# Two token halves on five engines: the order in which each engine takes turns between them, redone

## The chip, the cores and the metric

The kernel runs on all 8 cores of one Trainium2 chip. Each core has its own share of the batch and no core talks to another. The metric is the device time of the slowest core, in microseconds (us). A run's time is compared by the median of several.

## What is computed

The input x has 32 sequences of 256 tokens with 256 features, and each sequence has a context of 77 tokens. Two layers follow one another. The first is cross attention (16 heads of 16) and a quantized feed-forward layer; the second is cross attention and a mixture of 16 experts, of which 4 are chosen per token, with one shared expert.

```
x = x + attention(layernorm(x), ctx)                      # layer 0
xq = round(layernorm(x) * 127 / rowmax) ...               # activations to 8 bits
h  = xq @ ternary(w1).T                                   # 256 -> 1024
h  = silu(depthwise_conv1d(h) + b)                        # 3 taps along the tokens
x  = x + round(h * 127 / rowmax) @ ternary(w2).T * scale
x = x + attention(layernorm(x), ctx)                      # layer 1
s  = sigmoid(layernorm(x) @ gate_w.T)                     # 16 experts, 4 groups, best 2 groups, best 4
x  = x + sum_e s_e * (silu(h @ w1_e) * (h @ w3_e)) @ w2_e + shared expert
```

## The kernel before, in words

A core has 4 sequences, 1024 tokens. It treats them as two **streams** of 512 tokens, stream 0 and stream 1, that compute the same things on different tokens. A stream's tiles carry its number: `bank_A0` is PSUM bank A of stream 0, `arena1` the working memory of stream 1. Each stream has four PSUM banks of its own, A to D.

The work of a stream is one list of **steps**, made by `stream_steps`: layernorm (`ln`), keys and values, transposes (`xT`), query projection (`q`, two halves), then the attention of 4 tiles of 128 tokens. Each tile has three score chunks (`sc`), three groups of transposes of the probabilities (`pt`) and three of the products with the values (`av`), then the output projection (`oT`, `wo`). The feed-forward layer has 8 blocks of 128 hidden features (`ffh`). For each block TensorE makes the block (L674), ScalarE the centre and left taps (L795, L802), VectorE the right tap (L973, L977), GpSimd adds the left tap of even blocks, ScalarE applies SiLU (L809), TensorE transposes the block (L684) and VectorE takes the maxima (L984). From the maxima comes one scale per token (`mx`), which TensorE broadcasts (`sbc`, L659). VectorE then scales and rounds the eight blocks (`q2`, L1204 and L1215, the *pairs* of the text below), and TensorE multiplies by the second weight (`w2`, L697, 4 times 8 bf16 matmuls: the first 8 take the blocks as they become ready). VectorE adds the result to x (L1222) and takes its statistics (L954 to L965); GpSimd makes the reciprocal root; ScalarE normalizes (L838).

After the second attention comes the router (`mT`, `gate`, `gateT`, then some 13 small VectorE steps, `cT`), whose weights go to DRAM and come back broadcast to all partitions. Then 17 experts: `h1` and `h3` on TensorE (L733, 6 matmuls each), SiLU on ScalarE (L919), the routing weight on GpSimd (L1359), the product on VectorE (L1263), its rounding to two parts on ScalarE (L928) and GpSimd (L1365), and `y` on TensorE (L747, 12 matmuls). The weights of each expert are loaded per stream by SyncE (`load`) and split into two parts by ScalarE (L899) and VectorE (L1239) (`split`).

**What sets the order.** Every engine has a program for each stream, a generator that stops at a `yield` ahead of each piece of its work. `merge` runs the two programs by a written table, one string of digits for each engine: each digit says from which stream the engine takes its next piece (a *turn*).

```python
for g in TURNS[engine]:
    next(programs[int(g)], None)
```

Within a stream the order is that of its steps, always; the table decides only how the two are interleaved on that engine. Engines wait for one another by semaphores, which are attached to the pieces: whatever the table, an instruction waits for its data and for its buffer, and all that stands behind it on its engine waits too. The table of before has some digits more than there are pieces for VectorE, ScalarE and GpSimd; they do nothing.

ScalarE evaluates exp in the attention, SiLU in the feed-forward layer and in the experts, and tanh in the router. Where a function is not in the table that is loaded, the build puts a table load ahead of it.

## Time and profile before

| | us |
|---|---|
| median of 3 runs | 368.82 |
| lowest and highest of the runs | 368.63, 382.79 |
| span of the profiled execution, slowest core | 366.4 |
| spans of the 8 cores | 364.3 to 366.4 |
| TensorE busy | 332.2 |
| VectorE busy | 226.4 |
| ScalarE busy | 177.7 |
| GpSimd busy | 165.8 |

The span runs from the first instruction to the last on the slowest core, in one execution taken by the profiler, for which no other time than the span is listed. The runs' median is 368.82 - 366.4 = 2.4 us above it: that much lies around the span. TensorE is busy in 91% of it. The matmuls are pipelined and the ends of their bars are modelled, so the starts of two rows tell more than their lengths.

### The profile page before, as it was taken

Reading aid. Unit: us, or ns where it says so; the run is one execution under the profiler, and the core shown is the slowest. Engines: PE = TensorE matmul, PEld = TensorE weight load, DVE = VectorE, ACT = ScalarE, POOL = GpSimd, SP = SyncE. Lnnn points to the kernel's source line nnn. Section 1 sums busy time; section 2 is a strip of 40 time slices with the busy share of each in tenths; the row PEclk is TensorE's granted clock in tenths of the full one; section 3 lists DMA queues with packets and bytes.
Section 4 is the critical chain, followed back from the end, with each engine's and each line's share of the span. In section 5 each row is a group of like instructions: output and inputs, shape, how many; then the busy total and the mean of one; then the engine's idle time right before and its main releaser. Section 6 shows DMA issues by size and latency. Waiting matters only on the chain.

```text
span 366.4 us, 5288 instructions; the slowest of 8 cores (364.3 to 366.4 us)
## 1 busy us (share of the span) xinstructions
PE 332.2 (91%) x1924; PEld 269.7 (74%) x1924; DVE 226.4 (62%) x493; ACT 177.7 (48%) x304; POOL 165.8 (45%) x130
## 2 busy tenths in 40 slices
PE   0899999998678577999999989999999999999996
PEld 0745888987455364566888866888988988889885
DVE  1507988577998996984977675446245434444333
ACT  1363456264877423375575654544345354443540
POOL 0388029811356236014000112567596568396781
PEclk9999999999999876999999999999999999999999
DMA  7997100011281000000014103342547774438203
GB/s 134 217 213 148 28 3 0 2 17 19 25 224 46 2 0 0 2 10 36 0 43 131 43 2 117 56 151 102 185 149 178 136 216 137 111 97 176 70 0 116
DMA packets 33445, 30.60 MB, mean 83 GB/s; under 512 B 22354, under 2 KB 25452, under 8 KB 33420
## 3 DMA queue, kind: packets, MB, share of 16 engines
q1 hardware_dynamic: 31620, 27.32, 30.0%
q10 hardware_dynamic: 1800, 2.94, 3.3%
q8 instruction: 16, 0.26, 0.3%
q14 instruction: 9, 0.07, 0.1%
HBM read 28.51 MB, written 1.74 MB: 83 GB/s over the span
## 4 chain that ended last, share of the span: by engine, by line
PE 55%; DVE 9%; ACT 4%; issue 1%; POOL 1%; POOLq 0%; DVEq 0%; ACTq 0%
PE bank_A L733 13%; PE bank_B L733 12%; PE bank_C L747 7%; PE bank_D L747 6%; PE bank_D L620 4%; PE bank_C L606 2%; DVE arena L1204 2%; PE bank_A L593 2%; PE bank_B L593 2%; PE bank_B L646 1%; ACT xn L838 1%; DVE am_block L984 1%; DVE arena L1215 1%; PE bank_A L697 1%; PE bank_B L674 1%; DVE arena L977 1%
## 5 line engine op out<-in xcount | busy, mean ns | idle before, releaser
L1239 DVE TENSOR_TENSOR w_lo<-raw_w,w_hi 128x768 fp32r<-128x768 f32 x34 | 40.9, 1213 | 33.6 <-ACT w_hi L899 33.6
L1359 POOL TENSOR_TENSOR arena<-arena 128x512 f32<-128x512 f32 x32 | 46.1, 1449 | 28.1 <-ACT arena L919 18.9
L1365 POOL TENSOR_TENSOR u_lo<-arena,u_hi 128x512 fp32r<-128x512 f32 x34 | 45.8, 1349 | 24.9 <-ACT u_hi L928 24.9
L928 ACT ACTIVATE u_hi<-arena 128x512 fp32r<-128x512 f32 x34 | 21.3, 631 | 65.5 <-DVE arena L1263 59.0
L1288 POOL TENSOR_TENSOR rstd<-var_eps,neg_half 128x4 f32<-128x4 f32 x8 | 8.1, 1018 | 96.0 <-DVE var_eps L965 96.0
L1263 DVE TENSOR_TENSOR arena<-arena,bank_B 128x512 f32<-128x512 f32 x34 | 23.0, 685 | 44.8 <-POOL arena L1359 42.6
L769 ACT ACTIVATE arena<-bank_C 128x512 f32<-128x512 f32 (+2 forms) x50 | 25.8, 525 | 40.3 <-PE bank_C L606 35.9
L620 PEld LDWEIGHTS bank_D<-vals,arena 128*128 128x128 f32 (+1 forms) x320 | 39.0, 192 | 2.1 <-issue 1.7
L620 PE MATMUL bank_D<-vals,arena 128*128 128x51 f32 (+3 forms) x320 | 39.1, 269 | 0.0
L899 ACT ACTIVATE w_hi<-raw_w 128x768 fp32r<-128x768 f32 x34 | 27.9, 834 | 0.5 <-PE bank_D L747 0.5
L733 PE MATMUL bank_A<-xmT_hi,w_hi 128*128 128x512 f32 x68 | 27.1, 399 | 0.3 <-ACT arena L919 0.3
L733 PE MATMUL bank_A<-xmT_hi,w_lo 128*128 128x512 f32 x68 | 26.7, 393 | 0.0
L733 PE MATMUL bank_B<-xmT_hi,w_hi 128*128 128x512 f32 x68 | 26.5, 390 | 0.0
L733 PE MATMUL bank_A<-xmT_lo,w_hi 128*128 128x512 f32 x68 | 26.5, 390 | 0.0
L733 PE MATMUL bank_B<-xmT_hi,w_lo 128*128 128x512 f32 x68 | 26.5, 389 | 0.0
L733 PE MATMUL bank_B<-xmT_lo,w_hi 128*128 128x512 f32 x68 | 26.5, 389 | 0.0
L606 PEld LDWEIGHTS bank_C<-ident,arena 128*128 128x128 f32 (+1 forms) x160 | 19.0, 141 | 9.9 <-ACT arena L769 3.0
L606 PE MATMUL bank_C<-ident,arena 128*128 128x128 f32 (+1 forms) x160 | 25.0, 277 | 0.4 <-ACT arena L786 0.3
L786 ACT ACTIVATE arena<-arena 128x924 f32<-128x924 f32 (+1 forms) x32 | 21.5, 710 | 7.3 <-DVE arena L1112 7.3
L919 ACT ACTIVATE arena<-bank_A 128x512 f32<-128x512 f32 x34 | 19.4, 587 | 9.7 <-PE bank_A L733 9.5
L1106 DVE TENSOR_REDUCE mx<-bank_A 128x6 f32<-128x462 f32 (+1 forms) x24 | 13.7, 574 | 15.8 <-PE bank_A L593 15.6
L593 PE MATMUL bank_B<-arena 128*128 128x308 f32 (+2 forms) x64 | 21.2, 435 | 0.6 <-DVE arena L1112 0.6
(172 smaller groups left out, 824.1 us busy)
## 6 DMA issues: line engine op xcount, KB each, us to landing
raw_w<-in_moe_w SPq DMA_DIRECT2D x34, 384.0 KB, 4.5
arena<-comb_rows SPq DMA_DIRECT2D x16, 512.0 KB, 6.5
raw_w<-in_ff_w ACTq DMA_DIRECT2D x4, 512.0 KB, 7.7
att_w<-in_att_w SPq DMA_DIRECT2D x6, 256.0 KB, 5.6
xin<-in_x SPq DMA_DIRECT2D x4, 256.0 KB, 7.6
out<-xr SPq DMA_DIRECT2D x4, 256.0 KB, 2.5
v_rows_scratch<-v_keys SPq DMA_DIRECT2D x4, 154.0 KB
v_rows<-v_rows_scratch SPq DMA_DIRECT2D x8, 72.0 KB, 3.2
```

What stands on the lines that cost most here:

```text
L593: mm = nc.tensor.matmul(bank[b][:, (lo - h0) * CTX:(hi - h0) * CTX], st.qT[:, o, t * P:(t + 1) * P], st.kblk[:, seq, o, lo - 8 * o:hi - 8 ...
L606: mm = nc.tensor.transpose(bank["C"][0:n, j * P:(j + 1) * P], st.prob[:, t % 2, r:r + n], ident[:])
L620: mm = nc.tensor.matmul(bank["D"][:, lo * VW:(hi + 1) * VW], st.probT[0:n, i, :], st.vals[0:n, t // (T // NB), c, 0:hi - lo + 1, :].rearra ...
L733: mm = nc.tensor.matmul(bank[b][:], w[:, k, :], x[:, k, :], start=j == 0, stop=j == 3 * KD - 1)
L747: mm = nc.tensor.matmul(st.yb[t // 2][:, t % 2 * D:(t % 2 + 1) * D], u[:, n % 2, t * P:(t + 1) * P], st.w2(w, n), start=n == 0 and j == 0 ...
L769: return nc.scalar.activation(out, src, func, **kw).then_inc(st.bank_free[b], 1)
L786: nc.scalar.activation(part, part, ACT.Exp, scale=HD ** -0.5).then_inc(st.p_ready, 1)
L899: nc.scalar.activation(st.w_hi[:, n % SPLIT_SLOTS, :], st.raw[:, n % RAW_SLOTS, :], ACT.Copy).then_inc(st.hi_ready, 1)
L1239: nc.vector.tensor_tensor(st.w_lo[:, n % SPLIT_SLOTS, :], st.raw[:, n % RAW_SLOTS, :], st.w_hi[:, n % SPLIT_SLOTS, :].bitcast(F32), ALU.su ...
L1263: nc.vector.tensor_tensor(st.m_t[:, n % 2, :], st.m_silu[:, n % 2, :], bank["B"][:], ALU.mult).then_inc(bank_free["B"], 1)
L1359: nc.gpsimd.tensor_tensor(st.m_silu[:, n % 2, :], st.m_silu[:, n % 2, :], st.comb_b[:, c % 2, j, :], ALU.mult).then_inc(st.u_ready, 1)
L1365: nc.gpsimd.tensor_tensor(st.u_lo[:, n % 2, :], st.m_t[:, n % 2, :], st.u_hi[:, n % 2, :].bitcast(F32), ALU.subtract).then_inc(st.ulo_read ...
```

## The change

Only the five strings of `TURNS` are new. One line of the file is gone, so a line number of the changed file is one less (L697 is L696 there). Cut to its core:

```diff
 TURNS = {
-    "sp": "01010001110011001001100101010010000101010001111011111010011",
+    "sp": "01010001100001110001000001100110111011001100010101111110011",
...
-    "pool": "0101100010000000010010000001111100111100100100100101001101101010000100100001001010111110110111100101"
-           "0110110000100111111",
+    "pool": "0101010110000000000010000011010101111000100001000000101011010101101011100011010101010110101110010111"
+           "0101111",
```

The changed strings take stream 0 further ahead of stream 1 from the feed-forward layer on. By the steps behind the digits: on TensorE, the transposes of stream 0 for the router stand at turn 208 in place of 231, its first expert (`h1`) at 219 in place of 236. In the last eleven turns of TensorE the order is as before.

What this does at three places follows, in the order of the built program. In the names the last digit is the stream (in `xsT_hi1_55` the one ahead of the underscore, in `inv21` the last).

TensorE, from the feed-forward layer to the second attention. Before, from the transposes of stream 1's block 4 on:

```order
L684 MATMUL bank_C1<-ident,arena1 128x128 x4
L674 MATMUL bank_B1<-xsT_hi1_55,w_hi1 128x512
L674 MATMUL bank_B1<-xsT_lo1_56,w_hi1 128x512
L674 MATMUL bank_B1<-xsT_hi1_55,w_hi1 128x512
L674 MATMUL bank_B1<-xsT_lo1_56,w_hi1 128x512
L697 MATMUL bank_A0<-ff_w2,arena0 128x256 x16
L684 MATMUL bank_D1<-ident,arena1 128x128 x4
L697 MATMUL bank_B0<-ff_w2,arena0 128x256 x16
L684 MATMUL bank_C1<-ident,arena1 128x128 x4
L684 MATMUL bank_D1<-ident,arena1 128x128 x4
L510 MATMUL bank_A0<-ident,xn0 128x128
L510 MATMUL bank_B0<-ident,xn0 128x128
```

Now, from the transposes of stream 1's block 1 on:

```order
L683 MATMUL bank_D1<-ident,arena1 128x128 x4
L673 MATMUL bank_A1<-xsT_hi1_55,w_hi1 128x512
L673 MATMUL bank_A1<-xsT_lo1_56,w_hi1 128x512
L673 MATMUL bank_A1<-xsT_hi1_55,w_hi1 128x512
L673 MATMUL bank_A1<-xsT_lo1_56,w_hi1 128x512
L696 MATMUL bank_A0<-ff_w2,arena0 128x256 x16
L696 MATMUL bank_B0<-ff_w2,arena0 128x256 x16
L683 MATMUL bank_C1<-ident,arena1 128x128 x4
L673 MATMUL bank_B1<-xsT_hi1_55,w_hi1 128x512
L673 MATMUL bank_B1<-xsT_lo1_56,w_hi1 128x512
L673 MATMUL bank_B1<-xsT_hi1_55,w_hi1 128x512
L673 MATMUL bank_B1<-xsT_lo1_56,w_hi1 128x512
```

The second-layer matmuls of stream 0 (`bank_A0`, `bank_B0` from `ff_w2`) stand behind stream 1's block 7 before, and behind its block 4 now, and the two groups follow one another.

ScalarE, at the same place. Before, from stream 1's taps of block 6 on:

```order
L795 ACTIVATE arena1<-bank_A1,conv_b,conv_w 128x512
L802 ACTIVATE arena1<-bank_A1,conv_w 128x2x255
L809 ACTIVATE arena1<-arena1 128x512
L795 ACTIVATE arena1<-bank_B1,conv_b,conv_w 128x512
L809 ACTIVATE arena1<-arena1 128x512 x2
L838 ACTIVATE xn0<-xr0,shift0,rstd0 128x256 x4
L769 ACTIVATE arena0<-bank_A0 128x512
L769 ACTIVATE arena0<-bank_B0 128x512
L769 ACTIVATE arena0<-bank_D0,att_bcol 128x512
L769 ACTIVATE arena0<-bank_C0,att_bcol 128x512
L786 ACT_TABLE_LOAD
```

Now, from the same taps on (L794 is the centre tap, L801 the left one):

```order
L794 ACTIVATE arena1<-bank_A1,conv_b,conv_w 128x512
L801 ACTIVATE arena1<-bank_A1,conv_w 128x2x255
L837 ACTIVATE xn0<-xr0,shift0,rstd0 128x256 x4
L808 ACTIVATE arena1<-arena1 128x512
L768 ACTIVATE arena0<-bank_A0 128x512
L768 ACTIVATE arena0<-bank_B0 128x512
L794 ACTIVATE arena1<-bank_B1,conv_b,conv_w 128x512
L808 ACTIVATE arena1<-arena1 128x512
L768 ACTIVATE arena0<-bank_D0,att_bcol 128x512
L808 ACTIVATE arena1<-arena1 128x512
L768 ACTIVATE arena0<-bank_C0,att_bcol 128x512
L785 ACT_TABLE_LOAD
```

The normalization of stream 0 (`xn0`) and the copies of its transposes (`arena0` from `bank_A0`, `bank_B0`) stand ahead of the taps of stream 1's block 7 (`arena1` from `bank_B1`) now, and behind them before.

ScalarE, from the router to the first experts of stream 0. Before, from the read of the router's scores of stream 0 on:

```order
L769 ACTIVATE arena0<-bank_C0 16x512
L838 ACTIVATE xn1<-xr1,shift1,rstd1 128x256 x4
L919 ACT_TABLE_LOAD
L919 ACTIVATE arena0<-bank_A0 128x512
L904 ACTIVATE xmT_hi1_57<-bank_A1 128x512
L904 ACTIVATE xmT_hi1_57<-bank_B1 128x512
L928 ACTIVATE u_hi0_53<-arena0 128x512
L769 ACTIVATE arena0<-bank_D0 16x512
L769 ACTIVATE arena1<-bank_C1 16x512
L919 ACTIVATE arena1<-bank_A1 128x512
```

Now, from the read of the transposed probabilities behind the router's scores on:

```order
L768 ACTIVATE arena1<-bank_C1 128x512
L918 ACT_TABLE_LOAD
L918 ACTIVATE arena0<-bank_A0 128x512
L768 ACTIVATE arena1<-bank_C1 128x512
L768 ACTIVATE arena1<-bank_C1 128x256
L785 ACT_TABLE_LOAD
L785 ACTIVATE arena1<-arena1 128x924
L785 ACTIVATE arena1<-arena1 128x308
L927 ACTIVATE u_hi0_53<-arena0 128x512
L768 ACTIVATE arena0<-bank_D0 16x512
L898 ACTIVATE w_hi1<-raw_w 128x768
L918 ACT_TABLE_LOAD
L918 ACTIVATE arena0<-bank_A0 128x512
```

The first two SiLUs of stream 0's experts (L918, `arena0` from `bank_A0`) now have the exp of stream 1's last tile (L785, `arena1`) between them, and three table loads stand where one stood.

## Rows read from the trace of the kernel before

**Rows 1.** The page: its first line, and TensorE's busy tenths in 40 slices.

```profile
span 366.4 us, 5288 instructions; the slowest of 8 cores (364.3 to 366.4 us)
...
PE   0899999998678577999999989999999999999996
```

**Rows 2.** Busy time by stretches: stretch, length, engines, granted clock, DMA share, GB/s.

```profile
120.00:140.00 20.00, 11.91 (x64) 8.77 (x63) 18.88 (x45) 6.34 (x11) 7.19 (x7) 0.81 0.00 1
...
200.00:220.00 20.00, 18.39 (x119) 14.82 (x117) 13.08 (x54) 12.83 (x23) 2.42 (x4) 1.00 0.08 22
220.00:240.00 20.00, 19.46 (x101) 15.38 (x100) 9.20 (x31) 8.68 (x16) 7.67 (x6) 1.00 0.44 116
...
280.00:300.00 20.00, 20.00 (x118) 17.72 (x117) 7.33 (x9) 8.26 (x14) 13.61 (x11) 1.00 0.72 180
```

**Rows 3.** Waits of TensorE: us in total, times, longest.

```profile
PE bank_B L674 <- DVE arena L977: 3.8, 3, 2.9
PE bank_A L510 <- ACT xn L838: 3.2, 1, 3.2
```

**Rows 4.** Waits of VectorE from 115 to 165 us.

```profile
DVE arena L1204 <- PE bank_D L659: 3.4, 1, 3.4
DVE gate_lo L1237 <- ACT gate_hi L890: 1.0, 1, 1.0
DVE xr L1222 <- PE bank_A L697: 0.6, 1, 0.6
DVE w_lo L1239 <- ACT w_hi L899: 0.5, 1, 0.5
DVE xr L1222 <- PE bank_B L697: 0.3, 1, 0.3
```

**Rows 5.** TensorE in order of time: start, length, line, operation.

```profile
128.21 3.64 PE L697 MATMUL bank_A<-ff_w,arena 128*128 128x256 bf16 x16
...
132.44 1.91 PE L697 MATMUL bank_B<-ff_w,arena 128*128 128x256 bf16 x16
...
166.79 1.93 PE L574 MATMUL bank_D<-arena,att_w 128*128 128x512 f32 x4
```

**Rows 6.** VectorE in order of time.

```profile
117.44 1.28 DVE L1204 TENSOR_TENSOR arena<-arena,bank_D 128x512 f32<-128x512 f32 x2
...
147.05 0.68 DVE L1204 TENSOR_TENSOR arena<-arena,bank_D 128x512 f32<-128x512 f32 x1
...
147.99 0.68 DVE L1204 TENSOR_TENSOR arena<-arena,bank_D 128x512 f32<-128x512 f32 x1
...
163.58 0.42 DVE L1123 TENSOR_TENSOR xn<-bank_D,rsum 128x256 f32<-128x256 f32 x1
```

**Rows 7.** Busy time in stretches of 2 us, columns as in rows 2.

```profile
126.00:128.00 2.00, 1.67 (x4) 1.16 (x4) 2.00 (x5) 0.63 (x1) 0.00 (x0) 0.50 0.03 8
...
138.00:140.00 2.00, 0.17 (x1) 0.20 (x2) 1.79 (x6) 0.92 (x2) 1.92 (x3) 0.80 0.00 0
```

**Rows 8.** ScalarE in order of time, idle time ahead in brackets.

```profile
128.44 0.78 ACT L795 ACTIVATE arena<-bank_B,conv_b,conv_w 128x512 f32<-128x512 f32 x1 [1.50 <-PE bank_B L674]
131.44 0.63 ACT L809 ACTIVATE arena<-arena 128x512 f32<-128x512 f32 x1 [2.22 <-POOL arena L1350]
...
139.08 2.08 ACT L838 ACTIVATE xn<-xr,shift,rstd 128x256 f32<-128x256 f32 x4 [5.00 <-POOL shift L1290]
141.73 0.60 ACT L769 ACTIVATE arena<-bank_A 128x512 f32<-128x512 f32 x1 [0.57 <-PE bank_A L510]
...
153.60 1.28 ACT L786 ACT_TABLE_LOAD   x1 [4.56 <-DVE arena L1112]
...
218.39 1.28 ACT L919 ACT_TABLE_LOAD   x1
219.68 0.60 ACT L919 ACTIVATE arena<-bank_A 128x512 f32<-128x512 f32 x1
```

**Rows 9.** The page's DMA issues: count, KB each, us to landing.

```profile
raw_w<-in_moe_w SPq DMA_DIRECT2D x34, 384.0 KB, 4.5
```

More of the change, by code:

```diff
@@ L134 @@
 TURNS = {
-    "sp": "01010001110011001001100101010010000101010001111011111010011",
-    "pe": "0010110011001100110000000011010011111100000000011101111000000100101000000110100110111011111111101100"
-           "1100000001000010011011011111111001001101000011010100000000000100010101001001010000110111111011010011"
-           "1111100100011111011100111111111011000010010111010100010110010101010010111110000100100010010001000001"
-           "0110101011101110111110111110001001111110011",
-    "act": "0000111010110010001010111000001110110000100001011111011011000100001000010000001101101111111111111000"
-           "1000000000010101100100001101100111100011111100111011111110100101001101100010010010101000111000111110"
-           "0001100001001000000011001101011010111011111111111010000110011000001101011101111011",
@@ L143 @@
-    "dve": "0001110100010110100101000100100010010001010100001101000000110101010101010000011010001101000001011010"
-           "0011110001111111100010010000010000011000010000111001110100100000100000001111010010110011111111111111"
-           "1111111011000101001100100100000000001010101000110110101111011011011111010110011111101100011110111100"
-           "0000000000001111111111111110001001010010111000011100001000000111110011111110110100101110000000010011"
-           "01001011110101011101010111101100101",
@@ L148 @@
-    "pool": "0101100010000000010010000001111100111100100100100101001101101010000100100001001010111110110111100101"
-           "0110110000100111111",
+    "sp": "01010001100001110001000001100110111011001100010101111110011",
+    "pe": "0001010101011001101001110000001011011010001001000100010010111001010101000010110100101101111111101100"
+           "1100000100001001001010111000011111011010100100000011011000000001000100010010100100001000010001101011"
+           "0111111101111011011011011101100111011110010110000100010011100110110010101011100111010110111001100010"
+           "0111011011011001010111011000111101111110011",
@@ new lines @@
+    "act": "0000011011101010101100001011010000010101010101001111101011000100100000100010000100111111111101001110"
+           "1100000000001011000100100000001101010111110101111010111100101111001000010010001000101101001110011100"
+           "01110111110100011010100110011011010111010100110101110111011111",
+    "dve": "0000111100001001110101000110001000000110001010100100011000001101010101001001001110100100001010110000"
+           "0011110001111110110101000010000010000001000100110000000000000000011010100001111111111111111010001010"
+           "1111111111111110001001101110000000000000001010101010011010001111000011111110111101000110010100100010"
+           "0111011011011110001000111111111101111010011010111011001100011011001101101100110111101110011",
```

## The prediction

> **What bounds the kernel now.** I began with the page: the span is 366.4 us, and TensorE's digits for its 40 slices are 9 but for the first two, the last, and slices 10 to 16 [rows 1]. The busy time by stretches puts numbers to the two kinds of stage [rows 2]. In the experts (from about 225 us on) TensorE has 20.00 of 20 us, and its work there is fixed, so nothing is to be had but a stall. At 120 to 140 us it has 11.91, and VectorE 18.88: there the quantized feed-forward layers of both streams pass through VectorE. So the end time is TensorE's work plus its idle time, and the idle time that an order can remove lies mainly at 80 to 160 us. Next, TensorE's waits: 3.8 us on the convolution outputs (L674) and 3.2 us on the layernorm of stream 0 ahead of its second attention (L510) [rows 3]. Last, VectorE's own waits at 115 to 165 us: 3.4 + 1.0 + 0.6 + 0.5 + 0.3 = 5.8 us, the 3.4 for the matmul that broadcasts stream 1's scales [rows 4]. In the other 44 of the 50 us it works, and needs these in any order. That is the figure to keep: a new order gains at most 5.8 us there.
>
> **Checkpoints.** I wrote the steps behind the digits of both tables in a row. The sets of steps agree, whatever their order, after TensorE's turn 87, 165 and 291 and after VectorE's turn 146 and 230. Before turn 87 both streams are in the first attention; turn 165 is the first half of stream 1's query projection for the second attention, which starts at 166.79 us now [rows 5]; 291 is amid the experts. VectorE's turn 230 ends with the row at 163.58 us [rows 6]. Between checkpoints only waits, and the matmul clock, can differ, so the sum has a term for each piece.
>
> **Term A, up to turn 87: -0.3 us.** Stream 0's transposes and query projection go ahead of stream 1's. Stream 1's transposes, which follow their layernorm tile by tile, then find all tiles ready, but the query projections wait for ScalarE's copies, which stand behind stream 1's layernorm. From 18 to 82 us TensorE's digits are all 9 [rows 1], so there is little to win. Bounds: -1.5 (all small waits gone) to +1.5 (as much put back).
>
> **Term B, to turn 165: -1.0 us.** This is where stream 0 is led ahead. (1) VectorE does stream 0's eight scale-and-round pairs in one piece. Before, the first began at 117.44, behind a convolution step of stream 1 (0.7) that now comes later: 116.8. A pair takes 147.99 - 147.05 = 0.94 us, so they end at 116.8 + 8 x 0.94 = 124.3 [rows 6]. (2) While they run, TensorE has one bf16 matmul per 0.94 us. Before, its clock fell in a stretch with 0.17 us of work in 2, and the matmuls at 126 us, behind a pause, ran at clock 0.50 [rows 7]: I take that again. Then 8 + 16 second-layer matmuls remain. Sixteen took 3.64 us at the lower level and 1.91 at full clock [rows 5], so 24 take 5.2 us, and are done at 129.5. (3) VectorE waits for them twice (0.7 + 0.7 us) and has stream 0's layernorm statistics done at about 131.7, so that its normalization, begun at 139.08 before [rows 8], could begin at about 133: six microseconds of lead. (4) Here the gain goes. ScalarE has, in this order, stream 1's taps of block 6 (to 134.4), the normalization of stream 0 (2.08, to 136.5), a SiLU (0.63), two copies of the transposes (0.60 each, overlapping to 1.1) and only then the centre tap of block 7 (0.78): 139.0 [rows 8]. VectorE is through with what does not need them at 135.8 and waits 3.2 us. (5) It waits 1.1 us more for stream 1's last transposes, which TensorE has behind the query projection of stream 0. (6) Stream 1's pairs no longer wait 3.4 us: VectorE has scores of stream 0 to do until the scales are broadcast. So the waits are 0.7 + 0.7 + 3.2 + 1.1 + about 0.5 (splitting weights) = 6.2 in place of 5.8; with a little more work of stream 0 done early, turn 230 ends at 163.7 against 164.0. (7) TensorE is then 1.0 us nearer to turn 165, as it has one transpose group more behind it and stream 1's transposes follow sooner: 165.8 against 166.8. Bounds: -5.8 (VectorE never waits) to +1.6 (rival 1).
>
> **Term C, to turn 291: +1.6 us.** Stream 0's router and first experts now run beside stream 1's attention. Before, TensorE was idle in 20.00 - 18.39 = 1.6 us of the handover and in 0.5 right after it [rows 2], 2.1 in all. The change says that no instruction is added, but ScalarE's order now goes SiLU, exp, SiLU, and two more table loads appear in the built program. Each is 1.28 us and runs only once its first user's wait is over: the load at 153.60 follows 4.56 us of waiting for that user's data, and the activation after the load at 218.39 starts at 219.68, at its end [rows 8]. Following the order there: the exp of stream 1's last tile is ready 1.2 us after TensorE wants it; stream 0's second SiLU holds the copy that the output projection needs by 1.4 us; and about 0.5 us each for the router's result and for the layernorm with its residuals, with 0.1 left over, make 3.7. 3.7 - 2.1 = +1.6. Bounds: -2.1 (nothing waits) to +3.2 (the loads wholly exposed and each small wait doubled). The routing weights' way through memory is covered: 11 us of matmuls stand between their transposes and the first expert output that needs them. So is SyncE's queue, where stream 1's first expert weights now stand behind three loads of stream 0 that wait for its splits: a load lands in 4.5 us [rows 9], and over 10 us of attention follow before they are split.
>
> In the skill, the page ScalarE: Activation LUTs, section What ACT_TABLE_LOAD costs, puts a switch at 1283 ns for the load and some 1380 ns of drain, 2.66 us together, and its rules say to finish one set of functions before switching. The trace agrees with the load, and shows no drain behind or ahead of it [rows 8]. By the page (the Trainium skill) term C would be some 2.8 us larger, an estimate from its figure; by the rows it stays.
>
> **Term D, the rest: 0.** TensorE is full there now [rows 2]; both tables end with the same eleven turns, and between 291 and them an expert of one stream has 5 us of matmuls to cover a chain of about 3.
>
> **The sum.** -0.3 - 1.0 + 1.6 + 0 = +0.3. The profiled span becomes 366.4 + 0.3 = 366.7 us; the runs' median of 368.82 is 2.4 us over that span, so I predict 369.1 us. For this kernel 2% is 7.4 us, about what a measurement can tell from no change.
>
> **The rivals.**
> 1. Slower: the matmul clock falls a second time. While VectorE makes stream 1's eight pairs (147 to 155 us), TensorE is behind stream 1's second layer with one matmul per 0.94 us, having done stream 0's early scores. If the clock is at its lower level (0.50, that is 1.2 GHz) at 155 us, the 8 + 16 matmuls take 5.2 us in place of 2.7, and stream 0's values behind them come later; turn 165 comes at 168.4, 2.6 us later: 371.7 us. It decides at whether TensorE is idle enough from 147 to 154 us; the nearest rows [rows 7] are about as idle.
> 2. Faster: ScalarE's detour of step 4 is covered, and the first clock fall doesn't happen, so VectorE waits for nothing up to turn 230. Then term B is -5.8 and the sum -4.5: 364.3 us. For it: the clock rows show a fall only after a fuller pause. Against it: the order of ScalarE's instructions is fixed, and 3.6 us of them stand between the lead and VectorE's next work.
> 3. Much faster: rival 2, and nothing waits in term C either: -0.3 - 5.8 - 2.1 = -8.2, 360.6 us. That is nearly the ceiling.
> 4. The lead does nothing: both orders fill the same two bounds and terms B and C are both 0: 368.5 us. It can't be told from my forecast by the time, only by the waits.
>
> **How the numbers follow.** Forecast 369.1: 0.38, by itself 367 to 371. Rival 1: 0.22. Rival 2: 0.17. Rival 3: 0.10. Rival 4: 0.08. A stall that I missed (a queue order that holds an expert chain, say 8 us or more): 0.05. Range: from between rivals 2 and 3 to 2 us above rival 1, 361.5 to 373.5 us, which leaves out rival 3's lower half and the missed stall. Faster by over 2% (below 361.4): rival 3 and a tail of rival 2, 0.12. Slower by over 2%: 0.05. Within 2%: 0.83.
>
> **What would show it.** Stream 0's second-layer matmuls (L696 in the changed file) end near 129.5 us; VectorE waits some 3 us for ScalarE near 136 to 139 us and no more 3.4 us for the broadcast; six table loads in place of four; waits of TensorE on ScalarE at about 205 to 225 us; stream 1's query projection near 165.8 us. I am wrong if VectorE has less than 3 us of waits between 115 and 165 us, if TensorE shows over 3 us of waits after 240 us, or if the clock's low stretches are much shorter or longer than now (two of about 6 us each).

## The result, and the profile after

The changed kernel takes 384.8 us (median of 4 runs, 384.49 to 410.09), the kernel before 369.17 us beside it. Some executions of any kernel here run in a slower state at a lower granted clock, as the one of 410.09 us did, and ratios are of the others alone. The ratio is 1.0431, with a 95% interval of 1.0405 to 1.0457. By the medians the changed kernel is slower by 15.6 us, and it lies 11 us above the upper end of my range.

The page of the changed kernel: its first line, and the busy tenths of TensorE and VectorE in 40 slices.

```profile
span 382.4 us, 5290 instructions; the slowest of 8 cores (376.2 to 382.4 us)
...
PE   0998999998677489699999989999899999799996
...
DVE  2326978666998995985767826571436534533333
```

The span is 382.4 us against 366.4 [rows 1]. The two new instructions are ScalarE's table loads. TensorE's digits fall to 4 in the feed-forward layers, where 5 was the lowest, and a 6, an 8 and a 7 stand further on where there were 9s, the 7 among the last experts. Next, busy time by stretches, in the columns of [rows 2]:

```profile
120.00:140.00 20.00, 14.19 (x69) 9.91 (x69) 18.17 (x37) 5.18 (x8) 11.36 (x9) 0.77 0.00 1
200.00:220.00 20.00, 18.91 (x120) 14.40 (x119) 15.57 (x54) 13.69 (x24) 1.86 (x2) 1.00 0.13 40
...
280.00:300.00 20.00, 19.75 (x116) 17.21 (x115) 7.90 (x8) 8.66 (x14) 14.58 (x11) 1.00 0.69 158
320.00:340.00 20.00, 17.50 (x91) 14.69 (x90) 8.09 (x8) 7.92 (x13) 12.79 (x10) 0.91 0.76 201
```

VectorE is as full at 120 to 140 us as before (18.17 against 18.88), and GpSimd, the fifth engine in the row, now works 11.36 us beside it where it worked 7.19. TensorE's waits, as in [rows 3]:

```profile
PE bank_A L696 <- DVE arena L1214: 6.7, 8, 1.1
PE bank_C L683 <- ACT arena L808: 2.7, 2, 2.1
PE bank_C L605 <- ACT arena L785: 2.6, 2, 1.7
PE bank_A L509 <- DVE xn L1163: 2.3, 3, 1.0
PE bank_A L732 <- DVE w_lo L1238: 2.3, 1, 2.3
PE bank_D L658 <- DVE inv L1194: 2.2, 1, 2.2
```

**Where the time went.** I counted TensorE's matmuls turn by turn on all eight cores of both traces and took the start of the turns at my checkpoints. In medians over the cores, from the first matmul to turn 87 it takes 71.8 us instead of 69.2 (+2.6); from 87 to 165 92.4 instead of 87.3 (+5.0); from 165 to 291 126.4 instead of 123.4 (+3.0); from 291 to the end 76.3 instead of 72.8 (+3.5). These are my terms A to D, which I had at -0.3, -1.0, +1.6 and 0. All four are worse than forecast. The cores do not stall in quite the same places, so these medians add to 14.1 us, where the medians of the eight spans lie 15.4 us apart and the slowest cores 16.0.

**VectorE in the feed-forward layer.** The rows that answer to [rows 6]: VectorE from 121 us on, in order of time.

```profile
121.47 1.28 DVE L1203 TENSOR_TENSOR arena<-arena,bank_D 128x512 f32<-128x512 f32 x2 [0.92 <-PE bank_D L658]
122.67 1.26 DVE L1214 TENSOR_SCALAR arena<-arena 128x512 bf16<-128x512 f32 x1
123.85 0.67 DVE L1203 TENSOR_TENSOR arena<-arena,bank_D 128x512 f32<-128x512 f32 x1
124.45 0.90 DVE L1214 TENSOR_SCALAR arena<-arena 128x512 bf16<-128x512 f32 x1
125.26 0.68 DVE L1203 TENSOR_TENSOR arena<-arena,bank_D 128x512 f32<-128x512 f32 x1
125.86 0.89 DVE L1214 TENSOR_SCALAR arena<-arena 128x512 bf16<-128x512 f32 x1
126.67 0.67 DVE L1203 TENSOR_TENSOR arena<-arena,bank_D 128x512 f32<-128x512 f32 x1
```

And GpSimd in the same stretch:

```profile
121.24 2.40 POOL L1318 TENSOR_TENSOR arena<-kT,headmask 128x616 f32<-128x616 f32 x2
123.60 2.87 POOL L1330 TENSOR_TENSOR vals<-v_rows,rowmask 128x640 f32<-128x640 f32 x2
126.43 2.76 POOL L1318 TENSOR_TENSOR arena<-kT,headmask 128x616 f32<-128x616 f32 x2
```

A pair of scaling (L1203) and rounding (L1214) now takes 125.26 - 123.85 = 1.41 us, not the 0.94 of [rows 6]. The scaling, which reads the PSUM bank, is as long as ever (0.67). The rounding, from SBUF to SBUF, takes 0.89 to 1.26 us. GpSimd has six operations in a row here, about 1.4 us each, so they end near 123.6, 125.0, 126.4 and 127.8. The roundings end at 123.93, 125.35 and 126.75: each about 0.3 us after a GpSimd operation has ended, so VectorE waits in mid-order for GpSimd, with no semaphore between them (this is read from the times alone; two experiments below test it). Over all cores, 38 of the 128 roundings of this kernel run wholly beside GpSimd, at a median of 0.89 us, and 82 away from it, at 0.42; in the kernel before none is wholly beside it.

The Trainium skill, SBUF — State Buffer, section Who interferes with whom, states such a rule: VectorE and GpSimd share a pair of ports that one instruction holds to its end, a `tensor_scalar` in a two-port fast mode needs it, as does an instruction with two SBUF inputs against a GpSimd instruction that reads SBUF, and one with a single SBUF input outside those modes does not. The trace agrees on all three forms: 0.42 to 0.89 for the rounding, 0.96 to 1.42 in median for the difference `w_lo<-raw_w,w_hi` (two SBUF inputs), 0.68 beside GpSimd and away from it for the scaling.

**The last experts.** VectorE, GpSimd, then TensorE near 325 us:

```profile
325.52 3.87 DVE L1238 TENSOR_TENSOR w_lo<-raw_w,w_hi 128x768 fp32r<-128x768 f32 x2 [2.69 <-ACT w_hi L898]
```

```profile
324.10 2.54 POOL L1364 TENSOR_TENSOR u_lo<-arena,u_hi 128x512 fp32r<-128x512 f32 x2 [1.99 <-ACT u_hi L927]
326.60 1.98 POOL L1358 TENSOR_TENSOR arena<-arena 128x512 f32<-128x512 f32 x1
```

```profile
329.45 0.50 PE L732 MATMUL bank_A<-xmT_hi,w_hi 128*128 128x512 f32 x1 [2.30 <-DVE w_lo L1238]
```

In the new order the two streams' steps stand in pairs on each engine. Two low-weight differences follow one another on VectorE (3.87 us for both) while GpSimd works from 324.10 to 328.58, and TensorE needs the second. In the stretches of 2 us that follow, TensorE's granted clock is at the lower level for most of the time:

```profile
330.00:332.00 2.00, 2.00 (x7) 1.56 (x6) 0.00 (x0) 1.85 (x3) 0.72 (x1) 0.60 0.56 89
332.00:334.00 2.00, 2.00 (x7) 1.57 (x6) 0.00 (x0) 0.00 (x0) 1.79 (x2) 0.54 1.16 230
```

That is so on half of the cores. On cores 1 to 4 the wait is 2.0 to 2.1 us, the clock stays at 1.00 behind it, and the turns from 291 on take 75.6 us, 2.9 more than before. Core 0 has the same wait of 2.0 us, its clock falls to 0.60 and 0.54, and the turns take 76.9 us. On cores 5 to 7, with a wait of 2.3 us and the lower clock, they take 77.6 to 78.0.

### The profile page after: what moved, and what is told of

Read it like the earlier page. It is cut to its first block, busy times and chain, and to the rows that moved or that the text cites. A ratio compares the mean times of both kernels' runs of the same rounds, so it can differ in the third digit from the quotient of the medians.

```text
span 382.4 us, 5290 instructions; the slowest of 8 cores (376.2 to 382.4 us)
## 1 busy us (share of the span) xinstructions
PE 340.5 (89%) x1924; PEld 273.6 (72%) x1924; DVE 232.4 (61%) x493; ACT 179.4 (47%) x306; POOL 169.9 (44%) x130
## 4 chain that ended last, share of the span: by engine, by line
PE 51%; DVE 22%; POOL 8%; ACT 8%; DMA 6%; issue 4%; ACTq 1%; DVEq 0%; POOLq 0%
PE bank_A L732 7%; PE bank_B L732 7%; PE bank_D L619 6%; POOL arena L1358 4%; PE bank_C L746 4%; PE bank_D L746 4%; PE bank_B L645 3%; DMA arena<-comb_rows 3%; POOL u_lo L1364 3%; PE bank_B L592 3%; PE bank_C L605 3%; ACT xn L837 3%; DMA att_w<-in_att_w 3%; DVE arena L1203 3%; PE bank_A L592 3%
## 5 line engine op out<-in xcount | busy, mean ns | idle before, releaser
L1364 POOL TENSOR_TENSOR u_lo<-arena,u_hi 128x512 fp32r<-128x512 f32 x34 | 46.9, 1386 | 52.2 <-ACT u_hi L927 52.2
L1238 DVE TENSOR_TENSOR w_lo<-raw_w,w_hi 128x768 fp32r<-128x768 f32 x34 | 42.4, 1258 | 33.3 <-ACT w_hi L898 33.2
L1358 POOL TENSOR_TENSOR arena<-arena 128x512 f32<-128x512 f32 x32 | 47.3, 1487 | 22.8 <-ACT arena L918 14.9
L1287 POOL TENSOR_TENSOR rstd<-var_eps,neg_half 128x4 f32<-128x4 f32 x8 | 9.4, 1177 | 87.6 <-DVE var_eps L964 87.6
L732 PE MATMUL bank_B<-xmT_hi,w_hi 128*128 128x512 f32 x68 | 27.4, 403 | 0.0
L785 ACT ACTIVATE arena<-arena 128x924 f32<-128x924 f32 (+1 forms) x32 | 22.0, 714 | 8.9 <-DVE arena L1111 8.9
L918 ACT ACTIVATE arena<-bank_A 128x512 f32<-128x512 f32 x34 | 19.6, 588 | 9.2 <-PE bank_A L732 9.0
L592 PE MATMUL bank_A<-arena 128*128 128x308 f32 (+2 forms) x64 | 21.3, 438 | 1.9 <-ACT arena L768 1.7
```

The costliest lines, as they stand in the source:

```text
L592: mm = nc.tensor.matmul(bank[b][:, (lo - h0) * CTX:(hi - h0) * CTX], st.qT[:, o, t * P:(t + 1) * P], st.kblk[:, seq, o, lo - 8 * o:hi - 8 ...
L732: mm = nc.tensor.matmul(bank[b][:], w[:, k, :], x[:, k, :], start=j == 0, stop=j == 3 * KD - 1)
L785: nc.scalar.activation(part, part, ACT.Exp, scale=HD ** -0.5).then_inc(st.p_ready, 1)
L1238: nc.vector.tensor_tensor(st.w_lo[:, n % SPLIT_SLOTS, :], st.raw[:, n % RAW_SLOTS, :], st.w_hi[:, n % SPLIT_SLOTS, :].bitcast(F32), ALU.su ...
L1358: nc.gpsimd.tensor_tensor(st.m_silu[:, n % 2, :], st.m_silu[:, n % 2, :], st.comb_b[:, c % 2, j, :], ALU.mult).then_inc(st.u_ready, 1)
L1364: nc.gpsimd.tensor_tensor(st.u_lo[:, n % 2, :], st.m_t[:, n % 2, :], st.u_hi[:, n % 2, :].bitcast(F32), ALU.subtract).then_inc(st.ulo_read ...
```

## The experiments

At certain turns the sets of steps done so far are equal in both orders, so the strings can be cut there and joined crosswise. I chose three cuts: TensorE turns 97, 165 and 291 (VectorE 106, 230, 356; ScalarE 59, 116, 216; GpSimd 26, 37, 74; SyncE 9, 9, 36). In the diffs below a step is written stream:step, as `1:ffh.2`, and only the strings change unless code is shown. Times against before are the ratio of the interleaved runs times 368.3 us, about the median of the kernel before in these rounds (368.0 to 369.5), which makes the changed kernel +15.9 us; lengths of stretches are medians over the eight cores of a profiled execution.

### One stretch at a time

```diff
 e1_first    turns of every engine up to cut 1 from the new strings, the rest old
 e1_ffn      cut 1 to cut 2 new, the rest old
 e1_second   cut 2 to cut 3 new, the rest old
 e1_last     from cut 3 on new, the rest old
```

> The new order up to the end of the first attention (TensorE turn 97, VectorE 106, ScalarE 59, GpSimd 26, SyncE 9), the old one after it. In the changed kernel TensorE begins turn 97 3.6 us later than before. Theory 'local' (each stretch pays for its own order, nothing is handed on or won back): 372.8 us, +3.6. Rival 'handed on' (the loss of each stretch depends on the order of the stretch after or before it, so a piece alone gives little): within 1 us of before, or, if the old order behind it absorbs the late start, under +1.

> The new order only between those turns and TensorE turn 165 (VectorE 230, ScalarE 116, GpSimd 37): the feed-forward layer. Theory 'local': 373.5 us, +4.4, with the pairs of rounding on VectorE at 1.35 us or more while GpSimd works, and TensorE's clock under full speed in 120 to 140 and 160 to 180 us. Rival 'handed on': under +1. Theory 'order' of the prediction's rival (VectorE packed, no cost): -1 to 0.

> The new order only between TensorE turn 165 and 291 (VectorE 230 to 356, ScalarE 116 to 216, GpSimd 37 to 74, SyncE 9 to 36): second attention, routing and the first half of the experts. Theory 'local': +3.2, so 372.4 us, of which two ScalarE table loads are 2.6 us busy and at most that on the path. Rival 'handed on': under +1.

> The new order only after TensorE turn 291 (VectorE 356, ScalarE 216, GpSimd 74, SyncE 36): the last experts. The changed kernel loses 4.9 us there, 2.3 of them at one wait of TensorE for VectorE's w_lo. Theory 'local': 374.1 us, +4.9, and that wait is in the trace again. Rival 'handed on' (VectorE and GpSimd collide there only because of how far stream 1 has come): under +1, no wait over 1 us for w_lo.

| new stretch | ratio (95%) | us | length of that stretch, before → now |
|---|---|---|---|
| first attention | 1.0101 (1.0077 to 1.0125) | +3.7 | 77.5 → 81.1 |
| feed-forward | 1.0125 (1.0109 to 1.0141) | +4.6 | 79.0 → 83.4 |
| second attention, first experts | 1.0110 (1.0082 to 1.0137) | +4.0 | 123.4 → 127.1 |
| last experts | 1.0044 (1.0030 to 1.0058) | +1.6 | 72.8 → 74.5 |

The losses are local: outside its own stretch each of these kernels is within 0.5 us of the old lengths. They add to 13.9 of the 15.9 us. The last stretch was forecast at +4.9 and missed: it keeps only half of its loss (1.7 against 3.5 us by the lengths), and its wait for low weights is 1.05 us instead of 2.0 to 2.3. What the stretches ahead hand over makes that collision worse.

### Is it VectorE beside GpSimd, or the order?

In the feed-forward stretch, VectorE from stream 0's first convolution step to its turn 230 takes 75.3 us in `e1_ffn` against 71.4 before. Idle time is 0.6 of that difference (7.5 against 6.9 us). The roundings are 2.6 us longer in sum, and a step of the first quantization (L1164, also a `tensor_scalar` from SBUF to SBUF) 0.8; one operation that was beside GpSimd before (L1195) is 0.9 shorter. Two kernels move only GpSimd's two key-block products of stream 0, away from the roundings in the new order and beside them in the old:

```diff
 e2_gpsimd_apart, from e1_ffn, GpSimd:
-1:ffh.0 1:ffh.2 0:kblk 1:vmask 0:kblk 1:ffh.4
+1:ffh.0 0:kblk 0:kblk 1:ffh.2 1:vmask 1:ffh.4
 e2_gpsimd_beside, from the kernel before, GpSimd:
-0:kblk 1:ffh.0 1:ffh.2 1:vmask 1:ffh.4 1:ffh.6 0:kblk
+1:ffh.0 1:ffh.2 1:vmask 1:ffh.4 0:kblk 0:kblk 1:ffh.6
```

> The new order in the feed-forward layer alone (+4.6 us over before), with GpSimd's two key-block products of stream 0 moved from behind stream 1's value mask into the 5 us in which GpSimd waits just before. VectorE's and everybody else's order is untouched. Theory 'beside' (an operation of VectorE that reads and writes SBUF alone takes about twice its time while GpSimd works): five of the six roundings at 0.84 to 1.26 us fall back to 0.42, VectorE is 2.2 to 2.6 us earlier, the loss falls to +2.0 to +2.5 (370.2 us). Rival 'order' (VectorE would wait later anyway, or the scores come late for another reason): the roundings are short again and the time stays within 0.5 us of 372.7.

> The kernel before with one change: the same two products of GpSimd moved behind stream 1's fifth convolution block, so that they run beside VectorE's first roundings (from about 122 us) instead of at 109 and 131. Theory 'beside': four or five roundings take 0.85 us instead of 0.42, +1.8 to +2.2 us in all (370.0 us). Rival 'order': the old order hides it in VectorE's wait of 3.4 us for stream 1's broadcast, and the time is that of before within 0.5 us.

Beside: ratio 1.0037 (1.0022 to 1.0052), +1.4 us where 1.8 to 2.2 was forecast, and the stretch is 80.8 us long against 79.0, +1.8. VectorE's rows:

```profile
121.66 0.42 DVE L1215 TENSOR_SCALAR arena<-arena 128x512 bf16<-128x512 f32 x1
...
123.25 1.37 DVE L1215 TENSOR_SCALAR arena<-arena 128x512 bf16<-128x512 f32 x1
124.54 0.67 DVE L1204 TENSOR_TENSOR arena<-arena,bank_D 128x512 f32<-128x512 f32 x1
125.14 0.83 DVE L1215 TENSOR_SCALAR arena<-arena 128x512 bf16<-128x512 f32 x1
```

GpSimd beside them, and TensorE's wait for the convolution that is queued behind:

```profile
121.65 5.40 POOL L1319 TENSOR_TENSOR arena<-kT,headmask 128x616 f32<-128x616 f32 x4
```

```profile
PE bank_B L674 <- DVE arena L977: 5.1, 3, 4.2
```

Only two roundings fall fully beside, fewer than I had counted, but the whole 1.3 us that they lose arrives at TensorE: its longest wait goes from 2.9 [rows 3] to 4.2. Nothing hides it, so the theory of the order falls here. Apart: ratio 1.0084 (1.0058 to 1.0111), +3.1 us in place of +4.6. The roundings' excess falls from 2.6 to under 1 us, VectorE's stretch from 75.3 to 73.3, TensorE's from 83.4 to 82.1. I had expected to win 2.1 to 2.6 us and got 1.5: VectorE is 2 us earlier, but of that 0.7 us is lost again before TensorE's turn 165, in waits of the second attention's start. So of the feed-forward's +4.6 us, 1.5 are shown to be these two products; another part of the same kind (L1164, 0.8 us longer) was not tried alone, and the cause of the other 3.1 us is not shown by an experiment.

### Table loads

```diff
-ACT.Silu
+ACT.Tanh if (n, st.g) == (0, 0) else ACT.Silu
```

This is made from `e1_second`; it computes tanh where stream 0's first expert calls for SiLU.

> The new order in the second stretch alone (+4.0 us), with tanh in place of SiLU for stream 0's first expert, so that its output is not SiLU's there; two of ScalarE's table loads (before that activation and before stream 1's last exponential) are gone, nothing else moves. Theory 'loads' (term C of the prediction): TensorE's waits of 0.97 and 0.72 us behind ScalarE go, 1.7 us are won: 370.3 us. Rival 'crowding' (stream 1's attention and stream 0's experts are interleaved so finely that TensorE waits for single tiles, and stream 1's first expert waits for its combine rows): at most 0.7 us are won.

Ratio 1.0072 (1.0050 to 1.0095), +2.6 us where `e1_second` has +4.0; the stretch is 125.0 us instead of 127.1. The waits of 0.97 us behind the exponential and 0.72 us ahead of the output projection are gone; one of 0.6 us for that projection is left. The theory of the loads holds: two loads of 1.28 us cost 1.4 to 2.1 us. The rest of the loss (1.6 us by the lengths, 2.6 by the runs) is not theirs. In the changed kernel's trace one new wait remains: GpSimd waits for the rows of the routing weights that come back from memory, and TensorE waits 1.0 us for what follows (0.3 to 1.5 us on the cores that I looked at, and nothing for it in the kernel before):

```profile
267.52 1.29 POOL L1358 TENSOR_TENSOR arena<-arena 128x512 f32<-128x512 f32 x1 [4.95 <-DMA arena<-comb_rows]
268.77 1.27 POOL L1364 TENSOR_TENSOR u_lo<-arena,u_hi 128x512 fp32r<-128x512 f32 x1
```

But old waits of the handover are gone in exchange. In medians over the cores TensorE's waits in this stretch come to 2.0 us before and to 1.6 without the loads, so they do not make up what is left. Without the waits, TensorE's starts lie 1.9 us further apart in sum. I take these for gaps ahead of single matmuls that the modelled bars cover (a bar of 0.39 us where the next start is 0.23 us on hides up to 0.16). That was not tried.

### The pair of low weights

```diff
 e3_last_mended, from e1_last:
 ScalarE  -0:u.12 1:u.8 1:split.10 0:split.14   +1:u.8 1:split.10 0:u.12 0:split.14
 VectorE  -0:split.14 1:split.10                +1:split.10 0:split.14
 e3_two_mended: the changed kernel with both of these and the GpSimd order of e2_gpsimd_apart
```

> The new order in the last experts alone (+1.6 us), with two swaps: on ScalarE stream 1's copy of u for expert 8 and its rounding of expert 10's weights stand ahead of stream 0's copy of u for expert 12, and on VectorE stream 1's low weights of expert 10 stand ahead of stream 0's of expert 14. Theory 'pairs' (that expert's low weights come late since they are queued behind the other stream's step on ScalarE and then take 2.0 us beside GpSimd): TensorE's only wait there, 1.05 us, and the slow clock behind it go; 368.5 us, within 0.4 of before. Rival 'moved' (the next pair is late instead): 369.5 or more, with another wait for low weights.

> The changed kernel (+15.9 us) with two mendings together: GpSimd's two key-block products moved apart from VectorE's roundings as before, and the two swaps in the last experts. If stretches stay local: the first wins 1.3 to 1.5 us as it did alone, the swaps win the wait of 2.1 us and up to 1.4 us of matmuls at the lower clock behind it: 379.5 to 381.5 us. Rival 'moved': the second wins under 1 us and the time stays above 382.

The first is at 1.0016 (0.9998 to 1.0034), and TensorE has no wait at all in the last stretch, which takes 72.9 us: the pair was the loss of this stretch, as far as the interval tells. The second is at 1.0271 (1.0247 to 1.0295), 379.6 us beside 369.5 for the kernel before: three small moves win 5.9 us of 15.9 in the changed kernel. The stretches say where: 81.1 instead of 83.2 in the feed-forward layer (-2.1), 73.9 instead of 76.3 in the last (-2.4); the other two are as in the changed kernel. The runs win some 1.4 us more than these medians.

### The first attention

Three attempts put back a part of the old order, each on what seemed to be its engine, and two more cut finer.

```diff
 e2_first_mended    ScalarE 1:q.0 ahead of 0:sc.0.0.2; VectorE old from turn 79
 e3_first_av        VectorE: 0:wo.0.3 and 0:lnf together ahead of 1:av.0.2.2, 0:quant as before
 e4_first_queries   TensorE 0-12, ScalarE and VectorE 0-13, GpSimd 0-4 old
 e4_first_middle    TensorE 65-84, VectorE 65-88, ScalarE 42-50 old
 e5_first_start     old from TensorE 62, VectorE 62, ScalarE 42, GpSimd 19, SyncE 5
```

> The new order in the first attention alone (+3.7 us), with two things put back: on ScalarE stream 1's second query copy stands ahead of stream 0's first exponential again, and VectorE's order from turn 79 (the end of the attention and stream 0's quantization) is the old one. Theory 'two places': TensorE's turn 30 is 0.7 us earlier than in that kernel, and turns 87 to 97 take 1.8 us less; the loss falls to +1.2 (369.2 us). Rival 'spread' (the loss is of many small waits): under 1 us is won.

> The new order in the first attention alone (+3.7 us), with VectorE's order changed in two places only: stream 0's last residual and its statistics stand together ahead of stream 1's attention output, and stream 0's quantization stands ahead of stream 1's residual and attention output where it did before; stream 1's scores keep their new place. Theory 'chain' (TensorE turns 87 to 97 are 1.8 us longer since the chain from stream 0's statistics to its quantized rows is started 2.7 us late by what was put between): these turns take at most 0.5 us more than before, the loss falls to +2.0 to +2.4. Rival 'spread': TensorE waits for stream 1 instead, and under 0.7 us are won.

> The new order in the first attention alone (+3.7 us), with the first 12 turns of TensorE, 13 of ScalarE and VectorE and 4 of GpSimd in the old order: both streams' queries ahead of all scores. Theory 'cover' (in the new order nothing stands on TensorE between a query and the scores that wait for ScalarE's copy of it, and the copies of stream 1 queue behind stream 0's normalization and exponential): the first 30 turns take at most 0.4 us more than before instead of 1.5, the loss falls to +2.0 to +2.6. Rival 'lead': stream 0's scores are later, and what was won is lost again by turn 62; +3.3 or more.

> The new order in the first attention alone, with the old order from TensorE's turn 65 to 84 (VectorE 65 to 88, ScalarE 42 to 50): there stream 0's second half of the output projection stands three turns earlier on TensorE, ahead of stream 1's last scores. Theory 'projection' (stream 0's normalization is 1.3 us later against TensorE in the new order, which makes turns 87 to 97 1.8 us longer): these turns take at most 0.6 us more than before and the loss falls to +2.0 to +2.6. Rival 'quantization' (VectorE's order from turn 88 makes it): they stay 1.2 us or more longer.

> The new order up to TensorE's turn 62 alone (VectorE 62, ScalarE 42, GpSimd 19, SyncE 5), the old one after it on every engine. In the new order of the whole first attention the first 30 turns take 1.5 us more, turns 87 to 97 1.8 us more. Theory 'local': turns 87 to 97 are as before, the loss is +1.7 to +2.0. Rival 'handed on' (they are longer because of what the first 62 turns hand over): +3 or more.

| kernel | ratio (95%) | turns 0 to 30 | 62 to 87 | 87 to 97 |
|---|---|---|---|---|
| e1_first | 1.0101 (1.0077 to 1.0125) | +1.5 | +0.1 | +1.8 |
| e2_first_mended | 1.0130 (1.0106 to 1.0155) | +1.6 | +1.8 | +0.9 |
| e3_first_av | 1.0123 (1.0105 to 1.0141) | +1.7 | +0.1 | +2.3 |
| e4_first_queries | 1.0085 (1.0070 to 1.0100) | +1.2 | +0.1 | +1.6 |
| e4_first_middle | 1.0159 (1.0111 to 1.0207) | +2.6 | +0.1 | +1.8 |
| e5_first_start | 1.0047 (1.0029 to 1.0064) | +1.9 | 0.0 | 0.0 |

Four of my five theories fell; that of `e5_first_start` held (+1.7 us). Putting one engine's order back gives a wait elsewhere: with VectorE old from turn 79 TensorE waits 1.45 us for stream 1's exponential instead; with the quantization put first it waits 2.3 us for stream 1's attention output in place of 0.7 and 1.0 us at two places. With the queries old, turns 8 to 12 take their old 5.0 us instead of 7.0, and the turns from 13 to 30 take 1.2 us more instead. `e4_first_middle` points to the order from turn 84 on, and the last kernel shows that the loss at 87 to 97 is not handed on from the start. So two places are shown, each local. The first is turns 8 to 12, 2.0 us longer in `e1_first`, `e5_first_start` and the changed kernel alike. (The turns to 30 also hold the first loads from memory, which differ by a microsecond and more from core to core.)

The second place is two things, and the medians hide it. In `e1_first` every core has the same two waits there, 0.7 and 1.0 us, where the kernel before has one of 1.0. On cores 0 and 1 the granted clock stays at 1.00 from 84 to 92 us, the eight matmuls of an output projection behind the waits take 1.89 us, and turns 87 to 97 take 8.9 us, 0.6 more than before. On the other six cores the clock over these 8 us is 0.79, the same eight take 2.4 to 3.5 us, and the turns 9.8 to 10.3. So 0.6 us is the waiting, and the 0.9 to 1.3 us more is the clock that falls behind it on some cores. In the changed kernel it falls on three of the eight, which is why its median there is +0.6 and that of `e1_first` +1.8. The last column of the table counts both. Which pair of steps makes either wait stays open.

### The clock

```diff
 e3_warm, from the kernel before, in TensorE's transposes:
                 claim(st, "B", key)
+                if key == ("xT", 1) and st.g == 0:
+                    for _ in range(26):
+                        nc.tensor.matmul(st.bank["A"][:, 0:D], ff_w2[:, 0, 0:P], ff_w2[:, 0, :], start=True, stop=True)
 e4_ffn_warm, from e1_ffn: 13 such matmuls into bank C ahead of the wait of step 0:pt.1.0.0
 e5_warm_broadcast, from the kernel before: 30 such matmuls into bank D ahead of the wait of 1:sbc, and
 TensorE  -0:xT.1 1:sbc   +1:sbc 0:xT.1
```

> The kernel before with 26 bf16 matmuls of 128x256 added on TensorE ahead of stream 0's transposes of the second attention, into a bank that the transposes then overwrite, to fill its wait of 3.2 us there. Theory 'clock' (TensorE falls to the lower clock because it idles there, and stream 1's broadcast, for which VectorE waits 3.4 us, comes out of that slow stretch): the granted clock of 138 to 146 us goes from 0.50 to 0.65 to full, VectorE's wait falls by 1.5 us, and the time by 1.0 to 1.8 us: 366.8 us. Rival 'hidden' (VectorE is late with something else): the clock is full and the time is within 0.4 us of before. Rival 'in the way': the added matmuls delay the transposes, +0.5 or more.

> The new order in the feed-forward layer alone (+4.6 us), with 13 bf16 matmuls of 128x256 added on TensorE into a bank that is overwritten, to fill its wait of 1.65 us for stream 0's first probabilities, ahead of the stretch of 158 to 162 us at granted clock 0.57. Theory 'clock' (the fall that the prediction's first rival names is on the path): the clock there is full, the second half of stream 1's matmuls takes 2.1 us instead of 2.6, TensorE's turn 165 is 0.8 to 1.2 us earlier, +3.6 us. Rival 'hidden' (VectorE, full in 150 to 162, is the bound): within 0.3 us of +4.6.

> The kernel before with 30 bf16 matmuls of 128x256 in TensorE's wait, as in e3_warm, and stream 1's broadcast ahead of stream 0's transposes on TensorE instead of behind them. e3_warm was 1.0 us faster than before, and VectorE still waited 2.3 us for the broadcast, which stood behind transposes that came one by one. Theory 'broadcast' (VectorE, full from there on, is the path): its wait falls to 1.2 us and the time to 2.0 us under before (366.4). Rival 'scores' (the transposes, and with them stream 0's queries and scores, are 0.8 us later, and that is the path): within 0.3 us of e3_warm or above it.

`e3_warm` is the one version that beats the kernel before: 368.65 us beside 369.53, ratio 0.9972 (0.9955 to 0.9990), 1.0 us faster (0.4 to 1.7), at the low end of the forecast. On core 5, the columns of [rows 2], and VectorE's wait:

```profile
138.00:142.00 4.00, 3.57 (x27) 2.45 (x26) 2.16 (x6) 2.38 (x5) 3.92 (x5) 1.00 0.00 0
142.00:146.00 4.00, 3.78 (x14) 1.91 (x13) 3.29 (x7) 1.48 (x3) 1.88 (x2) 1.00 0.00 0
```

```profile
DVE arena L1207 <- PE bank_D L662: 2.3, 1, 2.3
```

The granted clock is 1.00 in both stretches on all eight cores. In the kernel before it was 0.65 and 0.50 on core 6, and 0.50 to 0.57 and 0.71 to 1.00 on the others. VectorE waits 2.3 us for the broadcast on every core, instead of 3.4 [rows 4] (3.0 on one). That wait, 1.1 us shorter, agrees in size with what is won. The other two failed in their means. In `e4_ffn_warm` the clock fell all the same, a little later:

```profile
158.00:160.00 2.00, 2.00 (x9) 1.19 (x8) 1.98 (x5) 0.00 (x0) 0.00 (x0) 0.50 0.00 0
160.00:162.00 2.00, 2.00 (x15) 1.58 (x14) 1.46 (x4) 0.00 (x0) 0.00 (x0) 0.72 0.01 4
```

Its ratio is 1.0149 (1.0131 to 1.0167), 0.9 us worse than `e1_ffn`, which neither theory had, so whether that fall is on the path stays open. In `e5_warm_broadcast`, 1.0040 (1.0025 to 1.0054), TensorE had idled 1.7 us ahead of the added matmuls; they took 4.9 us where 26 had taken 3.0, and stood in the way: the wait for the broadcast was 3.9 us.

## Why the prediction was wrong

**The bound and the ceiling** held as read: TensorE's work did not change, and what changed was its idle time and its clock. But I read the ceiling of 5.8 us as the size of the matter. It bounds the gain; nothing bounds the loss at the same figure, and VectorE's own busy time, which I took for fixed ("needs these in any order"), was not: it is 3.5 us more in the feed-forward stretch of the changed kernel. Nor are TensorE's waits the whole price: at turns 87 to 97 and in the last experts the clock falls behind a wait on some of the cores.

**Term B** is where the sum first failed, at +5.0 instead of -1.0, and in its step (1): the eight pairs at 0.94 us. `e1_ffn` starts that stretch as before, so its times can be set against my steps. The first pair began at 116.6 (I had 116.8), but a pair beside GpSimd takes 1.41, and the last rounding ended at 126.8, not 124.3. I had the duration from rows away from GpSimd and did not look at what GpSimd would do there; the order of its string, which I had, shows the key blocks and the mask at that place. Step (3)'s lead was half of what I had. Against the same turn 97, ScalarE's normalization of stream 0 starts 2.5 us earlier in `e1_ffn` than before (medians), where the steps have it start 4.7 us earlier (139.08 - 134.4). The waits of steps (3) to (6) held in kind and nearly in size, about 7 us against 6.2. VectorE's waits in the changed kernel answer to [rows 4]:

```profile
DVE arena L972 <- ACT arena L794: 3.1, 1, 3.1
DVE am_block L983 <- PE bank_D L683: 1.5, 1, 1.5
DVE xr L1221 <- PE bank_B L696: 0.9, 1, 0.9
DVE arena L1203 <- PE bank_D L658: 0.9, 1, 0.9
DVE xr L1221 <- PE bank_A L696: 0.8, 1, 0.8
```

I had 3.2 for ScalarE's detour, 1.1 for the last transposes, 0.7 and 0.7 for the second layer, and no more 3.4 for stream 1's broadcast. Missed is the 0.9 for stream 0's own broadcast. Step (2), the low clock at the second layer, came too (granted clock 0.50 from 126 to 130 us in `e1_ffn`). Step (7) missed: TensorE's turn 165 was to follow VectorE's turn 230 by 2.1 us instead of 2.8, and in `e1_ffn` it follows by 3.4 (2.8 before, medians). So term B failed first by VectorE's own time, and then by 1.3 us more in how late TensorE follows.

**Rival 1**, the clock falling again at stream 1's second layer, happened: the last 16 matmuls there took 2.57 us, where 16 take 1.91 at full clock [rows 5].

```profile
165.23 2.57 PE L696 MATMUL bank_B<-ff_w,arena 128*128 128x256 bf16 x16
175.81 1.53 PE L573 MATMUL bank_D<-arena,att_w 128*128 128x512 f32 x3
```

My sign for it, turn 165 at 168.4, was passed for other reasons too: on this core it starts at 174.8 (166.8 before). It was also a poor sign: turn 165 is stream 1's query projection in the old order only, and in the new one that is turn 167, at 175.8. The 16 matmuls lost 0.7 us; whether that reaches the end was not shown.

**Term C** had a right mechanism in the table loads and about half the size: +3.0 against +1.6, inside my bound of +3.2 in the changed kernel, and outside it alone (+3.7 in length, +4.0 by the runs). The waits I named were there, at 0.97 (I had 1.2) and 0.72 (1.4):

```profile
211.52 1.28 ACT L918 ACT_TABLE_LOAD   x1
...
217.46 1.28 ACT L785 ACT_TABLE_LOAD   x1
218.76 1.32 ACT L785 ACTIVATE arena<-arena 128x924 f32<-128x924 f32 x2
...
221.83 1.28 ACT L918 ACT_TABLE_LOAD   x1
```

What I called covered by 11 us of matmuls was not: the routing weights of stream 1 come back from memory at 267.5 us, and its first expert waits for them. And I had no term for the short gaps.

The Trainium skill (ScalarE: Activation LUTs, What ACT_TABLE_LOAD costs) puts a switch at about 2.66 us of load and drain, so two at 5.3 us, an estimate from its figure. The trace agrees with the load, 1.28 us; removing two loads won 1.4 to 2.1 us of time, and an activation whose data are ready starts 1.30 us after its load does (218.76 - 217.46), so no drain is seen.

**Term D** failed outright: 0 against +3.5. The step was "an expert of one stream has 5 us of matmuls to cover a chain of about 3". The chain is that short only when the streams alternate. In pairs, ScalarE's rounding waits behind the other stream's step, two differences follow one another on VectorE at up to 2.05 us each, and the cover is gone. `e3_last_mended` undid this, and the loss of that stretch was gone. My missed stall ("a queue order that holds an expert chain") is this in kind, at a chance of 0.05 and one stall of 8 us, where there were smaller ones in each stretch.

**Term A** was -0.3 with bounds of -1.5 and +1.5, and came at +2.6. The step that failed was "digits are all 9 [rows 1], so there is little to win", which says nothing of what can be lost: 2.0 us at turns 8 to 12, where the queries and first scores of the two streams stand crosswise.

The range failed with the terms. My upper bounds add up to 1.5 + 1.6 + 3.2 + 0 = +6.3 us, 375.1 us, a little above the range's end and still 10 us short of the result: A, B and D each passed their bound. An order in which every term's gain is bounded by small waits, and its loss by nothing, adds its misses.

## What to carry to other kernels

Before costing a new order, lay the engines' orders side by side in time and look for SBUF-only operations of VectorE that fall beside GpSimd's: here each cost up to 1.1 us beside GpSimd operations of about 1.4 us, with no semaphore to show it. Where a schedule already fills its engine, a wait is rarely one engine's affair: put back a whole stretch on all engines at a common checkpoint to find the place, and only then a pair of steps. Look at every core before you explain a median: the same waits cost 0.6 us on one core and up to 1.9 on another, by the granted clock behind them. Read a full engine as a ceiling for the gain alone, and give each stretch of a reordered program its own chance of a new stall.

## What I had not expected of the hardware

Even an operation on 4 elements a partition is held up beside GpSimd: in the kernel before, the scaling of stream 1's inverse maxima (`inv<-inv`) at 139.18 us takes 1.07 us, where GpSimd begins its four key-block products at 139.00; in the changed kernel, away from GpSimd, the same line takes 0.17 us. So the kernel before showed the effect already. And idle matmul time can be worth filling: 26 matmuls whose result is thrown away made the kernel 1.0 us faster, since they kept the clock at 2.4 GHz for the work behind them, while 30 that began after 1.7 us of idling started at the lower level (granted clock 0.50 at 138 to 140 us) and took 4.9 us.
